# Last stage of a four-layer graph kernel: feature-major graph layers in split f32r passes, and 64-column expert tiles from gathered weights

### Which function is being tuned?

```python
def _gcn_layer(x, adj, W, b):
    support = jnp.einsum('bnf,fh->bnh', x, W)
    return jnp.einsum('bnm,bmh->bnh', adj, support) + b
def _L1_gnn_ref(batch_graph, adj, W1, b1, W2, b2, W3, b3):
    x = jax.nn.relu(_gcn_layer(batch_graph, adj, W1, b1))
    x = jax.nn.relu(_gcn_layer(x, adj, W2, b2))
    return _gcn_layer(x, adj, W3, b3)
def _L1_ffn_ref(x, Wg, bg, We, be):            # We: 16 experts of 256 x 256
    scores = jax.nn.softmax(jnp.mean(x, axis=1) @ Wg + bg, axis=-1)
    idx = jnp.argmax(scores, axis=-1)
    gate = jnp.take_along_axis(scores, idx[:, None], axis=-1)
    y = jnp.einsum('bsd,bdo->bso', x, We[idx]) + be[idx][:, None, :]
    return gate[:, :, None] * y
...
x = x + _L1_gnn_ref(_layernorm(x, axis=-1), adj, ...)
x = x + _L1_ffn_ref(_layernorm(x, axis=-1), ...)
```

### Which lines change?

The graph layers are kept with features on the partitions where that saves a transposition: layer 1 multiplies the aggregated features by `W1` with the weights stationary (`layer1`), and layers 2 and 3 multiply by the weights first (`support2`, `support3`) and by the adjacency after that. Each weight product is three f32r passes: the operand and the weights are split into a rounded part (`hi`, by ScalarE) and the remainder (`lo`, by VectorE), and hi x hi, hi x lo and lo x hi are added in PSUM. Biases of layers 1 and 2 ride in the relu. The expert product of a graph uses 64 stationary columns and writes 64 output partitions; its weights are no longer resident but are fetched per graph by SyncE (`load_wsel`, 256 KB each, eight per group), and the product of a group is made two loop steps after its graph layers (`gl`) instead of one. The order of every engine's loop is new. Lines taken out are those of the listing above and are left out here.

```diff
...
+        agg_hi = w_hi[:, 0:KD * GT * P].rearrange("p (k n) -> p k n", k=KD)
+        agg_lo = w_lo[:, 0:KD * GT * P].rearrange("p (k n) -> p k n", k=KD)
+        hT_hi = w_hi[:, KD * GT * P:2 * KD * GT * P].rearrange("p (k n) -> p k n", k=KD)
+        hT_lo = w_lo[:, KD * GT * P:2 * KD * GT * P].rearrange("p (k n) -> p k n", k=KD)
...
+            def load_wsel(g):
+                sp.wait_ge(expert_ready, g.n + 1)
+                sp.sem_inc(sp_held, 1)
+                wait(sp, out_mm, 2 * g.n)
+                sp.sem_inc(sp_held, 1)
+                for j in range(GT):
+                    for b in range(2):
+                        e = sp.value_load(expert[b * NODES:b * NODES + 1, g.slot, j:j + 1],
+                                          min_val=0, max_val=E1 - 1)
+                        sp.dma_start(wsel[:, j, b], we[ds(e, 1), :, :].rearrange("e (k p) n -> p (e k) n", p=P)
+                                     ).then_inc(wsel_in[j // 2], 16)
...
+            def stage_c(nxt2, nxt, prev, part=0):
                 def body(h, par):
+                    if prev:
+                        rsqrt(At(h, par, -1), mv2, mv4_done, ve2, ve4_done, rstd2, pow4_done, shift2, rstd4_done)
                     if nxt2:
                         gather_y(At(h, par, 2), part)
...
                     if nxt:
                         norm2(At(h, par, 1))
...
+                    if prev:
+                        gather_be(At(h, par, -1))
                 return body
...
+            def hi_agg1(g, k):
+                act.wait_ge(agg1_mm, 2 * g.n + k + 1)
+                act.activation(agg_hi[:, k], bank[k][:, :], ACT.Copy).then_inc(agg1_hi_ready, 1)
+            def relu1(g, o):
+                act.wait_ge(y1_mm, 2 * g.n + o + 1)
+                wait(act, hT_ready, 4 * g.n)
+                act.activation(hT[:, o], bank[2 + o][:, :], ACT.Relu, bias=gbT_sb[:, 0, o:o + 1]
+                               ).then_inc(h1_ready, 1)
+            def hi_h(g, layer, k):
+                act.wait_ge((h1_ready, h2_ready)[layer], 2 * g.n + k + 1)
+                act.activation(hT_hi[:, k], hT[:, k], ACT.Copy).then_inc(hT_hi_ready, 1)
+            def copy_s2(g, pair):
+                act.wait_ge(s2_mm, 2 * g.n + pair + 1)
+                act.activation(sup[:, 2 * pair:2 * pair + 2].rearrange("p j n -> p (j n)"), bank[pair][:, :],
+                               ACT.Copy).then_inc(s2_ready, 1)
+            def relu2(g, k):
+                act.wait_ge(y2_mm, 2 * g.n + k + 1)
+                act.wait_ge(hT_ready, 4 * g.n + 2)
+                act.activation(hT[:, k], bank[2 + k][:, :], ACT.Relu, bias=gbT_sb[:, 1, k:k + 1]
+                               ).then_inc(h2_ready, 1)
+            def copy_s3(g, pair):
+                act.wait_ge(s3_mm, 2 * g.n + pair + 1)
+                act.activation(sup[:, 2 * pair:2 * pair + 2].rearrange("p j n -> p (j n)"), bank[pair][:, :],
+                               ACT.Copy).then_inc(s3_ready, 1)
             def copy_n3T(g, pair):
                 act.wait_ge(n3T_mm, 2 * g.n + pair + 1)
...
                 wait(act, m_done, g.n)
...
                     g, gp = At(h, par), At(h, par, -1)
                     if cur:
...
+                        hi_agg1(g, 0)
+                        hi_agg1(g, 1)
+                        relu1(g, 0)
+                        hi_h(g, 0, 0)
                     if prev:
                         norm_x3(gp)
                     if cur:
...
+                        relu1(g, 1)
+                        hi_h(g, 0, 1)
                     if prev:
                         copy_n3T(gp, 0)
...
                         copy_n3T(gp, 1)
                     if cur:
...
+                        copy_s2(g, 0)
+                        copy_s2(g, 1)
+                    if cur:
+                        relu2(g, 0)
+                        hi_h(g, 1, 0)
+                        relu2(g, 1)
+                        hi_h(g, 1, 1)
                     if prev:
                         exp_lg(gp)
...
                     if nxt:
                         norm_x2(At(h, par, 1))
+                    if cur:
+                        copy_s3(g, 0)
+                        copy_s3(g, 1)
                 return body
...
+            def aggregate1(g):
+                pe.wait_ge(n2_done, g.n + 1)
+                pe.wait_ge(adjc_in[g.slot], 32 * (g.used + 1))
+                wait(pe, s3_ready, 2 * g.n)
+                for k in range(KD):
+                    for j in range(GT):
+                        mm = pe.matmul(bank[k][:, j * P:(j + 1) * P], n2[:, g.slot, j, k * P:(k + 1) * P],
+                                       adj_sb[:, g.slot, j], start=True, stop=True)
+                    mm.then_inc(agg1_mm, 1)
+            def layer1(g):
+                pe.wait_ge(agg1_hi_ready, 2 * g.n + 2)
+                wait(pe, b3_added, 2 * g.n)
+                for o in range(KD):
+                    cols = slice(o * P, (o + 1) * P)
+                    for k in range(KD):
+                        pe.matmul(bank[2 + o][:, :], gw_hi[:, 0, k, cols], agg_hi[:, k], start=(k == 0), stop=False)
+                        pe.matmul(bank[2 + o][:, :], gw_lo[:, 0, k, cols], agg_hi[:, k], start=False, stop=False)
+                    if o == 0:
+                        pe.wait_ge(agg1_ready, 2 * g.n + 2)
+                    for k in range(KD):
+                        mm = pe.matmul(bank[2 + o][:, :], gw_hi[:, 0, k, cols], agg_lo[:, k], start=False,
+                                       stop=(k == KD - 1))
+                    mm.then_inc(y1_mm, 1)
+            def passes(to, layer, j, n, k, first, final):
+                hi, lo = hT_hi[:, k, j * P:(j + 1) * P], hT_lo[:, k, j * P:(j + 1) * P]
+                a, w = ((hi, gw_hi), (hi, gw_lo), (lo, gw_hi))[n]
+                return pe.matmul(to, a, w[:, layer, k], start=first, stop=final)
+            def support2(g):
+                pe.wait_ge(hT_hi_ready, 4 * g.n + 2)
+                for j in range(GT):
+                    for n in range(3):
+                        if j == 0 and n == 2:
+                            pe.wait_ge(hT_ready, 4 * g.n + 2)
                         for k in range(KD):
...
+                            mm = passes(bank[j // 2][:, j % 2 * D:(j % 2 + 1) * D], 1, j, n, k,
+                                        n == 0 and k == 0, n == 2 and k == KD - 1)
+                    if j % 2:
+                        mm.then_inc(s2_mm, 1)
+            def aggregate2(g):
+                for j in (0, 1):
+                    pe.wait_ge(s2_ready, 2 * g.n + 1)
+                    pe.matmul(bank[2][:, j * P:(j + 1) * P], sup[:, j, 0:P], adj_sb[:, g.slot, j],
+                              start=True, stop=True)
+                pe.wait_ge(s2_ready, 2 * g.n + 2)
+                for j in (2, 3):
+                    mm = pe.matmul(bank[2][:, j * P:(j + 1) * P], sup[:, j, 0:P], adj_sb[:, g.slot, j],
+                                   start=True, stop=True)
+                mm.then_inc(y2_mm, 1)
+                for j in range(GT):
+                    mm = pe.matmul(bank[3][:, j * P:(j + 1) * P], sup[:, j, P:2 * P], adj_sb[:, g.slot, j],
+                                   start=True, stop=True)
+                mm.then_inc(y2_mm, 1)
+            def support3(g):
+                pe.wait_ge(hT_hi_ready, 4 * g.n + 3)
+                for r in range(2):
+                    for k in range(KD):
+                        if r == 0 and k == 1:
+                            pe.wait_ge(hT_hi_ready, 4 * g.n + 4)
+                        for n in range(2):
+                            for pair in range(2):
+                                passes(bank[pair][:, r * D:(r + 1) * D], 2, 2 * pair + r, n, k, n == 0 and k == 0, False)
+                    if r == 0:
+                        pe.wait_ge(hT_ready, 4 * g.n + 4)
+                    for pair in range(2):
                         for k in range(KD):
...
+                            mm = passes(bank[pair][:, r * D:(r + 1) * D], 2, 2 * pair + r, 2, k, False, k == KD - 1)
+                        if r == 1:
+                            mm.then_inc(s3_mm, 1)
+            def aggregate3(g):
+                for j in range(GT):
+                    pe.wait_ge(s3_ready, 2 * g.n + j // 2 + 1)
+                    mm = pe.matmul(bank[2 + j // 2][:, j % 2 * D:(j % 2 + 1) * D], adj_sb[:, g.slot, j],
+                                   sup[:, j], start=True, stop=True)
+                    if j % 2:
+                        mm.then_inc(y3_mm, 1)
...
             def graph_expert(g, pair):
...
+                pe.wait_ge(wsel_in[pair], 4 * 16 * (g.n + 1))
                 wait(pe, ysum_done, 2 * (g.n - 1) + pair + 1)
...
                 for j in range(2):
...
+                    for k in range(KD):
+                        for b in range(2):
+                            half = slice(b * NODES, (b + 1) * NODES)
```

(134 more changed lines are left out.)

186 lines of the change are left out of this document (53 added, 133 removed).

### What does the profiler show before the change?

The page is one execution under the profiler, slowest core; times in us unless marked ns, Lnnn a source line. Parts: engine busy times, 40 slices in busy tenths (PEclk is TensorE's granted clock), DMA queues, the critical chain, the costliest instruction groups (busy, mean ns, idle before and its releaser), DMA issues.

```text
span 1483.2 us, 29794 instructions
## 1 busy us (share of the span) xinstructions
PE 1374.4 (93%) x7892; PEld 1175.1 (79%) x7893; DVE 772.2 (52%) x2094; ACT 572.3 (39%) x1224; POOL 646.9 (44%) x792
## 2 busy tenths in 40 slices
PE   6999888459997999999999999999899999999996
PEld 5888777348887888888888888888787787787775
DVE  2656664564443344444445444444666666666664
ACT  4877666222322232323322233233443343343441
POOL 2443146746777762541330234100464664554522
PEclk9999988569999899999999999999999999999998
DMA  8365344435666654764443343210343343343312
GB/s 268 118 213 158 95 151 165 154 113 186 203 210 210 218 190 142 217 186 134 139 125 99 105 141 96 81 55 27 73 114 84 104 117 81 99 120 78 99 46 57
DMA packets 152302, 195.37 MB, mean 132 GB/s; under 512 B 31681, under 2 KB 124993, under 8 KB 152257
## 3 DMA queue, kind: packets, MB, share of 16 engines
q0 software_dynamic: 42496, 102.79, 23.4%
q1 hardware_dynamic: 109760, 92.05, 20.3%
HBM read 130.30 MB, written 64.49 MB: 131 GB/s over the span
## 4 chain that ended last, share of the span: by engine, by line
PE 58%; POOL 3%; DVE 2%; issue 2%; ACT 2%; DMA 0%; DVEq 0%; ACTq 0%; POOLq 0%
PE bank L1165 31%; PE bank L1252 10%; PE bank L1290 6%; PE bank L1238 5%; PE bank L1189 3%; POOL work L726 2%; PE bank L1157 2%; PE bank L1262 1%; ACT xg L963 1%; ACT work L810 1%; DVE work L1675 1%; POOL rstd L564 0%; DMA w_hi<-in_w 0%; DVE work L1606 0%; POOL w_lo L621 0%
## 5 line engine op out<-in xcount | busy, mean ns | idle before, releaser
L918 ACT ACTIVATE hsT_hi<-bank 128x512 fp32r<-128x512 f32 x142 | 84.9, 598 | 398.4 <-PE bank L1189 398.4
L1631 DVE TENSOR_TENSOR work<-bank,work 128x512 f32<-128x512 f32 x142 | 98.2, 692 | 197.0 <-ACT work L913 98.3
L1165 PE MATMUL bank<-w_hi,xsT_hi 128*128 x568 | 190.7, 417 | 0.0
L1252 PE MATMUL bank<-gw_sb,work 128*128 128x256 f32 x768 | 180.4, 385 | 0.9 <-ACT work L958 0.9
L1165 PE MATMUL bank<-w_lo,xsT_hi 128*128 x568 | 179.4, 398 | 0.0
L1165 PE MATMUL bank<-w_hi,xsT_lo 128*128 x568 | 176.8, 393 | 0.0
L810 ACT ACTIVATE work<-work,shift,rstd 128x256 f32<-128x256 f32 x192 | 99.3, 589 | 169.8 <-POOL shift L568 169.8
L1252 PEld LDWEIGHTS bank<-gw_sb,work 128*128 128x128 f32 x768 | 141.0, 190 | 19.1 <-ACT work L958 1.1
L1624 DVE TENSOR_TENSOR hsT_lo<-bank,hsT_hi 128x512 fp32r<-128x512 f32 x142 | 98.2, 692 | 102.6 <-ACT hsT_hi L918 102.6
L592 POOL DMA_INDIRECT xs_dram<-xg,slot_now x128 | 126.3, 987 | 51.4 <-issue 33.0
L717 POOL DMA_INDIRECT work<-ys_dram,slot_now x128 | 125.8, 983 | 47.7 <-issue 34.1
(11 more groups left out here) (155 smaller groups left out, 2609.2 us busy)
## 6 DMA issues: line engine op xcount, KB each, us to landing
work<-in_w POOLq DMA_DIRECT2D x48, 512.0 KB, 6.0
w_hi<-in_w POOLq DMA_DIRECT2D x48, 512.0 KB, 6.3
work<-xs_dram SPq DMA_DIRECT2D x142, 128.0 KB
ys_dram<-work SPq DMA_DIRECT2D x142, 128.0 KB
work<-in_x SPq DMA_DIRECT2D x16, 512.0 KB, 3.9
x_dram<-work SPq DMA_DIRECT2D x16, 512.0 KB, 3.1
n_dram<-work SPq DMA_DIRECT2D x16, 512.0 KB, 3.2
xg<-n_dram POOLq DMA_DIRECT2D x16, 512.0 KB, 4.5
```

Source lines behind the costliest of these rows:

```text
L918: act.activation(hsT_hi[:, i.slot], bank[0][:, :], ACT.Copy).then_inc(hsT_hi_ready, 1)
L1165: mm = pe.matmul(to, a[:, k * P:(k + 1) * P], w[:, ds(w_columns + k * n, n)], start=(a is hi and w is w_hi and k == 0), stop=(a is lo and ...
L1252: mm = pe.matmul(bank[2 + pair][:, j * D:(j + 1) * D], hT[:, 2 * pair + j, k], gw_sb[:, layer, k], start=(k == 0), stop=(k == KD - 1))
L1631: dve.tensor_tensor(h_sb[:, i.slot], bank[4 + i.slot][:, :], g_sb[:, i.slot], ALU.mult).then_inc(h_done, 1)
```

### How fast was the old version?

| | before |
|---|---|
| time of three runs, median (lowest to highest) | 1483.35 us (1482.12 to 1485.04) |
| the profiled execution | a span of 1483.2 us, beside these times |
| busy over the span: PE, DVE, ACT, POOL | 1374.4, 772.2, 572.3, 646.9 us |
| 1103 to 1377 us, ten groups of stage C: PE, DVE, ACT, POOL busy | 266.98, 180.16, 110.65, 154.59 us of 274 |
| granted TensorE clock there | 1.00 |
| start of one group's first adjacency product to the next one's | 1212.55 to 1239.92 us |
| gathers of eight row blocks by POOL in that group | 1213.24 to 1223.34 us |
| finish in that group (DVE): sums, gate products | 1.29 and 1.67 us |
| graph_sum, one 128x1024 add (DVE) | 1.28, 1.19 us |
| copy of one 128x512 bank (ACT), bias of one (DVE) | 0.60, 0.69 us |
| rstd of one group (POOL), first to last instruction | 1235.69 to 1237.57 us |

### Did it help?

The kernel now needs 6.5% more time.

The changed kernel took 1580.49 us (median of four runs, 1574.98 to 1584.68) where the kernel before took 1483.05 us: a ratio of 1.0655 (95% interval 1.063 to 1.068), 97 us slower. The forecast was 1497 us, in a range of 1440 to 1530.

A forecast was written before the change was run, and what follows sets the result against it. The prediction took one in-order loop across the engines, about 26.9 us per group, as the bound; late weights made it about 28.3. 1483 + 15 x 1.0 + 2 gave 1500 us; it predicted 1497, range 1440 to 1530.

The forecast's parts named there:

- the term for the fetch: Last stage, expert weights: 2 MB per group asked for after the gate, first half 2 us late, about 1.4 us reaching the loop.
- the loop without fetch: Last stage, per group: in-order steps on VectorE, GpSimd, ScalarE and TensorE sum to about 26.9 us, hardly less than 27.3.
- Plus 2 us at the tail: End of the kernel: a pipeline one group deeper adds 2 us.
- the direction: Whole kernel: slower, at a chance of 0.56, against 0.33 for faster and 0.11 for no change.
- the two savings: TensorE, last stage: three layers from 11.1 to about 2.85 + 2.86 + 2.86 us; expert step from 8.6 to at most about 7.4.

### Why was the prediction wrong?

**The main cause: the expert weights are fetched after the gate, and that fetch is far later than I took it for.** In one group of the trace the numbers come at 1270.41 us, SyncE reads a number and issues a fetch every 1.33 us, a fetch takes 4.1 us to land in the median, and the product starts 10.9 us after the numbers. With the fetch keyed to the group before, hence early, and all its bytes and issues kept, the kernel took 1501.74 instead of 1580.49 us: 79 of the 97 us. With no fetch after the first group it took 1494.65 us, so the traffic itself is worth no more than 7 us.

**The step that failed** was the term for the fetch. The forecast had the weights asked for 2.5 us before the next group starts and needed 2 us into it; "the first half should land some 2 us late, and about 1.4 us of that reaches the loop". By these terms the product starts 6.5 us after the numbers. It measured 10.9 us in that group and 9.5 to 12.0 in groups 3 to 15; TensorE's idle before the product was 5.77 us there, and in others 2.7 to 5.8. I had added up neither the register reads nor the issues one after another: the first issue came 1.1 us after the numbers, the fourth, which is the last that the first pair of tiles needs, 4.0 us after the first, and the product 5.8 us after that. And I treated the lateness as a small addition to the loop without fetch; in truth gate, fetch, expert product, layer 1, the normalization behind it (norm_x3), VectorE's chain and gate close a loop of their own, 10.9 + 22.4 = 33.2 us (10.86 + 22.37), which replaces the other one. The groups came at 32.98 us, not 28.3: the fetch cost 5.6 us of each beside the 27.35 us measured without it, not 1.4. "Plus 2 us at the tail" was 19: the last two steps wait 8.0 and 9.9 us for their weights with nothing else to do. The Trainium skill, "DMA: Bandwidth & Descriptors", section "Rules for kernel authors", says to issue a transfer early and wait for it late, because its fixed setup cost then overlaps; the kernel with the early fetch agrees, with 79 us for the same transfers. The same table of the Trainium skill says that spreading transfers over other issuing engines saves only issue time, not bandwidth; no run here tried that.

**A price that the forecast left out** is the clock. Behind the idle 5.77 us the product ran at a granted clock of 0.50, 1.2 GHz, and took 3.68 us instead of 1.95. In seven of nine groups it took 3.5 to 3.7 us, and in two 1.95. In the mean that is 1.3 us more per group, an estimate from these durations: no run takes the slow clock away and leaves the wait. Here the idle gap cost twice: once as a wait, once as slow work inside the loop.

**Right were** the direction, the two savings in the main, and where they go. The weight products of the three layers fell from 3.7 us each to 3.0, 3.4 and 3.6; the forecast was 2.85 each. The expert product fell from 8.6 to 3.9 us at full clock, a little below the half of it, 4.3 us, that I had given as the least. The Trainium skill, "TensorEngine Tiling (Array Packing)", section "Theoretical Speedup", gives up to 2x for a dimension of at most 64; the trace agrees, with sixteen instructions of 64 columns in 1.95 us where eight of 128 columns take 1.99. The rest of the 2.2x came along with the register-addressed operands of the kernel before, which are gone; no run tested that apart. And the loop through VectorE, GpSimd and ScalarE, forecast at 26.9 us, measured 26.3 us at full clock and 27.35 us in the mean once the fetch was out. That is why, even with no fetch, 1494.65 us is no better than before: the group had taken 27.46 us with TensorE busy all along, and now takes 27.35 us with TensorE idle for a fifth of it. The 10 us by which this kernel's span is longer lie at the ends: 2.3 us ahead of the first group, 4.5 in the first three groups, where the one fetch that is left is waited for, and 4.7 behind the start of the last group, less 1.4 in the steady ones.

**The loop was tested by shortening it**: with ScalarE's copies ahead of the next group's normalization the same kernel without fetch took 1481.04 us, 13.6 us less (12.3 with each set against the kernel before timed beside it). That is about half of what I expected, because the normalization then waited behind the copies. Lengthening it by a second pair of VectorE's sums, 1.22 us per group, cost 7.4 us (8.7 so compared) instead of 16 to 22; the segment grew by the 1.22 us expected, but products that had run at half clock returned to full clock and gave part of it back.

### What carries over to other kernels?

Before replacing resident data by a fetch that depends on a value computed in the loop, add up the whole path from that value to its first use (register read, every issue ahead, landing, and the clock granted to what runs after the wait: here 1.1, 4.0 and 5.8 us, and up to 1.7) and follow it round the loop: such a path need not add to the old loop, it may become a new and longer one. And when work is taken from TensorE that was always busy, add up the in-order chain of the other engines first; here 26.3 us of it stood right behind TensorE's 27.46, so some 6 us of saved matmul time per group (4.7 of the expert product, 1.3 of the weight products) could not become time.

### What was not expected of the hardware?

- Register-addressed fetches on SyncE's queue came 1.33 us apart, though each issue itself is 0.37 us; the read of the number took 0.46 us in the median (TENSOR_LOAD, 128 of them) and the arithmetic on it 0.15, and the rest are smaller register instructions and gaps.
- After the same idle 1.57 us, the last adjacency product ran in some groups at 1.99 us and in others at 2.6 to 3.3, so that with no fetch the groups went back and forth between 26.3 and 28.5 us.
- The costliest instruction of the rstd step on GpSimd took 1.44 us in most groups for the normalization that follows the gathers of eight row blocks, whether right behind them (with no fetch) or 5 to 8 us later (in the changed kernel), and 1.05 us for the other one; no run shows why.
